# All convolutions in the front, expert rows in regions with their gates, and one attention pipeline whose softmax product runs on VectorE

### What does this kernel compute?

```python
xn = layernorm(x)                                    # 4 x 512 x 512
# attention
q, k, v = split(conv1d(xn, conv_w, taps=3) + conv_b, 3)          # 128 columns each
qh, kh, vh = q @ wq + bq, k @ wk + bk, v @ wv + bv               # 16 heads of 64
p = softmax(where(causal, (qh / 8) @ kh.T, -1e9))                # blocks of 128 tokens
a = ((p @ vh) @ wo + bo) @ proj_w + proj_b
# experts
probs = softmax(xn @ gate_w.T); top2, idx = top_k(probs, 2); top2 /= sum(top2)
y = sum over the two of top2 * ((silu(xn @ w1[e].T) * (xn @ w3[e].T)) @ w2[e].T)
out = x + a + y
```

### What was edited?

The front now convolves all four batches and leaves the attention of batch 0 to the back; the parts of batches 1 to 3 go to DRAM and come back as they are needed. The first expert's weights are loaded while the convolutions run. The router's product is made of 512-column products instead of 128-column ones. Each expert has a region of 2176 rows in DRAM, so a row's place is known before the tile counts are, and each row carries its gate as column 513. In the experts block VectorE empties the output bank, multiplied by the gate and with half of the output bias added, where ScalarE copied it before. The back is one unrolled pipeline of 32 softmax steps of eight heads (four batches, two halves of the heads, four blocks), with three projection products (triples) of the next half in each step while there are any; the inverse row sums are multiplied into the probabilities on VectorE, as before. GpSimd only gathers and adds.

```diff
-            A.pe_proj(pe, 0, lambda n: A.pe_transpose_x(pe, TPB + n, n, xb[:, TPB + n, :], RING2))
-            A.pe_steps(pe, 0, lambda g, when: A.pe_fill(pe, 0, 1, g, when))
-            A.pe_out(pe, 0)
+            def conv(p):
+                u, part = p // PARTS, p % PARTS
+                b, n = u // PROJ, u % PROJ
...
+                for j in range(part * NJ // PARTS, (part + 1) * NJ // PARTS):
+                    tap, c = j // DC, j % DC
+                    last = three_passes(nc, banks[CONV_BANKS[u % 3]][:], cw[:, 0, n, j, :], cw[:, 1, n, j, :],
+                                        xT[b][:, 0, c, tap:tap + LEN], xT[b][:, 1, c, tap:tap + LEN],
+                                        j == 0, j == NJ - 1)
...
+            for i in range(TPB):
+                transpose_x(i)
+            pe.wait_ge(zeroed, 7)
+            for p in range(UNITS * PARTS):
+                if p == 3:
+                    router(0)
...
+                if p == 13:
+                    transpose_logits(3)
+                if p == 17:
+                    ranks()
+                conv(p)
...
+            sp.wait_ge(cw_lo, PROJ)
             for i in range(FIRST):
                 at = slice(PIECE_AT[i], PIECE_AT[i + 1])
                 sp.dma_start(t["first_raw"][:, at], experts[0, :, at]).then_inc(t["first_loaded"], 16)
...
+            def biased_y(n):
+
+                d.wait_ge(y_done, n)
+                d.wait_ge(gate_kept, n)
+                if not isinstance(n, int) or n > 1:
+                    d.wait_ge(y_stored, (n - 1) * 16)
+                v.scalar_tensor_tensor(ysb[:], yP[:], t["tile_gates"][:, bass.ds(n - 1, 1)], t["half_pjb"][:],
+                                       ALU.mult, ALU.add).then_inc(y_copied, 1)
...
+            for st in range(STEPS):
+                n, k = st // 2, st % 2
+                if n + 1 < NT:
+                    gather(n + 1, k)
+                add(n, k)
+                if st in (3, 11):
+                    load_qkv(2 + st // TPB // 2)
...
+            for g in range(STEPS):
+                wo, outs = at_step(g)
+                if g + 3 < STEPS:
+                    scores(g + 3)
+                if outs is not None:
+                    widen(outs)
+                if triple_at(g, 0) is not None:
+                    project(triple_at(g, 0))
+                values(g)
+                if triple_at(g, 1) is not None:
+                    project(triple_at(g, 1))
+                if wo is not None:
+                    mix(wo)
+                if g + 1 < STEPS:
+                    transpose_p(g + 1)
+                if triple_at(g, 2) is not None:
+                    project(triple_at(g, 2))
...
+            def inverse(st):
+                d.wait_ge(p_ready, st + 1)
+                v.reciprocal(rinv[:, st % 2, :], rsum[:, st % 4, :]).then_inc(inv_ready, 1)
+                d.wait_ge(inv_ready, st + 1)
+                v.tensor_tensor(s[:, st % RINGS], s[:, st % RINGS],
+                                rinv[:, st % 2, :].unsqueeze(2).to_broadcast([P, GH, P]), ALU.mult).then_inc(p_scaled, 1)
...
+            for g in range(STEPS):
+                outs = at_step(g)[1]
+                pT_copy(g)
+                if g + 1 < STEPS:
+                    inverse(g + 1)
+                if g:
+                    kv_copy(triple_at(g - 1, 2))
+                if g + 3 < STEPS:
+                    mask_scores(g + 3)
+                kv_copy(triple_at(g, 0))
+                if g + 3 < STEPS:
+                    max_scores(g + 3)
+                if outs is not None:
+                    finish(outs)
+                kv_copy(triple_at(g, 1))
+            finish(NT - 2)
+            finish(NT - 1)
```

More of the change, by code:

```diff
@@ L135, in build @@
         )
[L138 to L143, removed]
@@ L643, in front @@
-def front(nc, t, banks, x, gate, weights, experts, xn_d, xg_d, base_d):
+        base = aligned(nc.sbuf_base)
+        t["base"] = base
+        t["first_raw"] = nc.alloc_sbuf_tensor_at("first_raw", [P, PIECE_AT[FIRST]], F32, offset=base)
+        quarter = [base + 4 * WCOLS * i for i in range(5)]
+        t["quarter"] = quarter
+        hi_quarter, lo_quarter = Placed(nc, quarter[1], quarter[2]), Placed(nc, quarter[3], quarter[4])
+        t["pw"] = hi_quarter("pw", [P, PROJ, 2, H * DH], F32R)
@@ L648, in front @@
+        front(nc, t, banks, x, gate, conv_w, columns, proj_b, experts, xg_d, qkv_d)
+        experts_block(nc, t, banks, x, experts, (wq, wk, wv), bv, wo, proj_w, xg_d, y_d, qkv_d)
+        back(nc, t, banks, x, y_d, qkv_d, out)
+def front(nc, t, banks, x, gate, conv_w, columns, proj_b, experts, xg_d, qkv_d):
     ctx = ExitStack()
     with ctx:
-        def sb(name, shape, dt=F32):
-            return ctx.enter_context(nc.sbuf_tensor(name, shape, dt))
         def sem(name):
             return ctx.enter_context(nc.semaphore(name))
-        ident, slot, gates = t["ident"], t["slot"], t["gates"]
@@ L667, in front @@
-        var, std, rstd, tmp = (sb(n, [P, NT]) for n in ("var", "std", "rstd", "tmp"))
-        less, ones = sb("less", [P, P]), sb("ones", [P, P])
-        lane, eno = sb("lane", [P, 1]), sb("eno", [P, NE])
-        dumps, tails = sb("dumps", [P, NPAD]), sb("tails", [P, SPARE])
-        tileno = sb("tileno", [1, EXPERT_TILES])
-        prob, work, first, second, before, upto = (sb(n, [P, NT, NE]) for n in ("prob", "work", "first", "second", "before", "upto"))
-        col = sb("col", [P, 4, NT])
@@ L674, in front @@
-        need, needi = sb("need", [P, 6, NE]), sb("needi", [P, NE], I32)
-        padf, pads = sb("padf", [P, 3, NPAD]), sb("pads", [P, NPAD], I32)
-        cmp = sb("cmp", [1, EXPERT_TILES, NE - 1])
-        texp, texi = sb("texp", [1, EXPERT_TILES]), sb("texi", [1, EXPERT_TILES], I32)
-        assert nc.sbuf_base >= front_at + 4 * PIECE_AT[FIRST], "the first expert's weights come over buffers in use"
-        A = Attention(nc, ctx, t, banks, weights, "f_", first=True)
-        zrow = nc.alloc_sbuf_tensor_at("zrow", [P, DM], F32, offset=A.pjb_at)
@@ new lines, in front @@
+        cw = rest("cw", [P, 2, PROJ, NJ, W], F32R)
+        xb = rest("xb", [P, NT, ROW])
+        zrow = middle("zrow", [P, ROW])
+        gTf, g128 = middle("gTf", [P, DC, NE]), middle("g128", [P, DC, P], F32R)
+        lT = nc.alloc_sbuf_tensor_at("lT", [2 * NE, 2, LEN], F32, offset=t["shared_at"])
+        stats, mv = rest("stats", [P, NT, 6]), rest("mv", [P, NT, 2])
+        var, std, rstd, tmp = (rest(n, [P, NT]) for n in ("var", "std", "rstd", "tmp"))
+        less, ones = middle("less", [P, P]), middle("ones", [P, P])
@@ new lines, in front @@
+        eno, region = rest("eno", [P, NE]), rest("region", [P, NE])
+        tileno = rest("tileno", [1, EXPERT_TILES])
+        prob, work, first, second, before, upto = (rest(n, [P, NT, NE]) for n in ("prob", "work", "first", "second", "before", "upto"))
+        col = rest("col", [P, 4, NT])
+        need, needi = rest("need", [P, 4, NE]), rest("needi", [P, NE], I32)
+        padrow, padrowi = rest("padrow", [1, NE]), rest("padrowi", [1, NE], I32)
+        cmp, cmpe = rest("cmp", [1, EXPERT_TILES, NE - 1]), rest("cmpe", [1, EXPERT_TILES, NE - 1])
@@ new lines, in front @@
+        texp, texi = rest("texp", [1, EXPERT_TILES]), rest("texi", [1, EXPERT_TILES], I32)
+        trow, over = rest("trow", [1, EXPERT_TILES]), rest("over", [1, EXPERT_TILES])
+        gates, slot = rest("gates", [P, TOPK, NT]), rest("slot", [P, TOPK, NT], I32)
+        logits, rank, total = banks[6], banks[T_BANKS[0]], banks[T_BANKS[1]]
+        x_loaded = [sem(f"x_loaded{g}") for g in range(len(GROUPS))]
+        cw_loaded = [sem(f"cw_loaded{n}") for n in range(PROJ)]
+        gate_loaded, columns_loaded, pjb_loaded = sem("gate_loaded"), sem("columns_loaded"), sem("pjb_loaded")
@@ L799, in transpose_logits @@
                     i = b * TPB + n
[L800 to L801 removed]
+                    last = nc.tensor.transpose(logits[:, i * 2 * NE:(i + 1) * 2 * NE], lT[:, b % 2, n * P:(n + 1) * P],
+                                               ident[0:2 * NE, 0:2 * NE])
                 last.then_inc(logits_done, 1)
[L804 to L810 removed]
@@ L811, in _ @@
-            transpose_logits(BATCH - 1)
-            pe.wait_ge(A.zeroed, 4)
-            pe.wait_ge(A.conv_pieces_lo, TAPS)
-            for n in range(PROJ - 1):
-                A.pe_conv(CONV_BANKS[n], n, range(TAPS * DC))
-            pe.wait_ge(picked_ready, 1)
-            mm(rank[:, 0:NT * NE], less[:], work[:], start=True, stop=False)
-            mm(rank[:, NE:NT * NE], ones[:], upto[:, 0:NT - 1, :], start=False, stop=True)
-            mm(total[:, 0:NE], ones[:], upto[:, NT - 1, :], start=True, stop=True).then_inc(rank_done, 1)
@@ new lines, in _ @@
+            for i in range(TPB):
[4 more added lines that the diff above has]
+                    router(0)
+                if p == 4:
+                    transpose_x(4)
+                    transpose_x(5)
+                if p == 5:
+                    transpose_x(6)
```

(331 more changed lines are left out.)

1066 lines of the change are left out of this document (308 added, 758 removed).

### What did one profiled run look like?

How to read it: one execution, slowest core, us unless ns; L and a number is a source line. 1 busy time by engine, 2 the same in 40 slices (tenths; PEclk the granted TensorE clock), 3 DMA queues, 4 the chain that set the end, 5 groups by cost and what they waited for, 6 DMA issues and landing times. The chain is left out here.

```text
span 994.9 us, 17826 instructions
## 1 busy us (share of the span) xinstructions
PE 924.4 (93%) x5592; PEld 805.9 (81%) x5593; DVE 414.2 (42%) x740; ACT 326.9 (33%) x905; POOL 488.0 (49%) x347
## 2 busy tenths in 40 slices
PE   3699997899999999999999999999979899899877
PEld 2477775899999999999999999999967687677655
DVE  6835883512221222122222212221216864983793
ACT  4315662422221222122212222221215544552483
POOL 3505760570921912909309275450005775776675
PEclk9899999899999999999999999999999999999999
DMA  9303547351531521534314344231005025112311
GB/s 340 107 19 138 202 182 273 125 177 32 170 107 42 171 95 45 179 95 152 125 38 168 103 139 138 67 102 42 22 32 170 22 65 190 42 42 95 117 44 64
DMA packets 41824, 111.35 MB, mean 112 GB/s; under 512 B 4864, under 2 KB 9984, under 8 KB 41792
## 3 DMA queue, kind: packets, MB, share of 16 engines
q1 hardware_dynamic: 22128, 64.52, 19.1%
q0 software_dynamic: 7280, 23.86, 7.1%
q10 hardware_dynamic: 12384, 22.55, 6.9%
HBM read 81.03 MB, written 29.88 MB: 111 GB/s over the span
## 5 line engine op out<-in xcount | busy, mean ns | idle before, releaser
L86 PE MATMUL bank<-whi,xTh 128*128 x624 | 218.8, 351 | 3.5 <-DVE xTl L1319 3.5
L88 PE MATMUL bank<-whi,xTl 128*128 x624 | 215.5, 345 | 0.0
L87 PE MATMUL bank<-wlo,xTh 128*128 x624 | 215.0, 345 | 0.0
L1078 POOL CAST whi<-shared 128x1536 fp32r<-128x1536 f32 (+2 forms) x49 | 67.5, 1378 | 237.3 <-PE bank L1203 197.0
L1314 DVE TENSOR_TENSOR act<-silu,bank 128x384 f32<-128x384 f32 x78 | 43.0, 551 | 301.8 <-PE bank L1190 301.7
L1085 POOL TENSOR_TENSOR wlo<-shared,whi 128x1536 fp32r<-128x1536 f32 (+1 forms) x42 | 150.9, 3593 | 3.4
L1256 ACT ACTIVATE silu<-bank 128x384 f32<-128x384 f32 x78 | 39.4, 505 | 275.1 <-PE bank L88 275.1
L86 PEld LDWEIGHTS bank<-whi,xTh 128*128 128x128 f32 x624 | 118.2, 189 | 6.3 <-issue 4.2
L87 PEld LDWEIGHTS bank<-wlo,xTh 128*128 128x128 f32 x624 | 118.3, 190 | 2.5
L88 PEld LDWEIGHTS bank<-whi,xTl 128*128 128x128 f32 x624 | 117.8, 189 | 0.6
L86 PE MATMUL bank<-whi,aTh 128*128 x234 | 95.4, 408 | 3.0 <-DVE aTh L1329 3.0
(11 more groups left out here) (245 smaller groups left out, 1728.8 us busy)
## 6 DMA issues: line engine op xcount, KB each, us to landing
shared<-in_experts SPq DMA_DIRECT2D x28, 768.0 KB, 4.3
shared<-in_experts SPq DMA_DIRECT2D x14, 832.0 KB, 4.4
xrow<-dispatched_rows ACTq DMA_DIRECT2D x39, 256.0 KB, 2.7
expert_rows<-ysb ACTq DMA_DIRECT2D x39, 256.0 KB, 2.0
xb<-in_x SPq DMA_DIRECT2D x4, 1024.0 KB, 8.2
first_raw<-in_experts SPq DMA_DIRECT2D x4, 768.0 KB, 8.7
res<-in_x SPq DMA_DIRECT2D x12, 256.0 KB, 3.8
out<-res SPq DMA_DIRECT2D x12, 256.0 KB, 2.3
```

Source lines behind the costliest of these rows:

```text
L86: nc.tensor.matmul(out, hi, rhi, start=first, stop=False)
L87: nc.tensor.matmul(out, hi, rlo, start=False, stop=False)
L88: return nc.tensor.matmul(out, lo, rhi, start=False, stop=last)
L1078: return eng.activation(dst, src, ACT.Copy) if eng is nc.scalar else eng.tensor_copy(dst, src)
```

### How long did it take before?

| | |
|---|---|
| median of 3 runs | 1000.91 us (998.48 to 1002.52) |
| span of the profiled execution | 994.9 us |
| TensorE (PE) busy | 924.4 us, 93% |
| VectorE (DVE) busy | 414.2 us, 42% |
| ScalarE (ACT) busy | 326.9 us, 33% |
| GpSimd (POOL) busy | 488.0 us, 49% |
| PE in slices 8 to 29 of 40 | busy 9 tenths in each |
| DVE in the last nine slices | 5 to 9 tenths |

### Did it help?

Slower: a run takes 0.84% more time than it did.

The changed kernel takes 1007.62 us (1006.6 to 1010.22) against 1001.52 us: a ratio of 1.0084, 95% interval 1.0061 to 1.0108. It is slower by 0.8%, and the prediction of 983 us was wrong in direction. The profiled execution spans 1006.8 us, against 994.9. The second difference, 11.9 us, is larger than that of the medians, 6.1 us: the profiled execution of the kernel before lies 3.6 us under its shortest timed run (998.48 us), that of the changed kernel 1.7 us under a run of 1008.5 us, near the middle.

The account below looks back on a forecast made before the run. Three stages set the time: front to near 167 us, experts filling TensorE until about 738, back 257. Savings of 17 + 4 - 1 = 20 us, less 2 for coupling, gave 983 us, between 966 and 1005.

Parts of the forecast that it names:

- The scatter runs beside the convolutions, at no cost: Front: the scatter of rows to DRAM runs beside the convolutions; the sum gave it no time of its own.
- The front ends near 150 us: Front: convolutions about 103 us, transposes and router 21, start 22, routing waits 5; ends near 150 us, 17 us earlier.
- The first expert's weights are loaded early and save 4 us: Start of the experts: the first expert's weights are already there, where TensorE stood for most of 165 to 175 us; 4 us.
- The back gives nothing: 256 us, as long as before: Back: 25 x 7.2 + 7 x 5.8 = 221 us, some 25 until the first step, 10 of tail: 256 us.
- VectorE decides the pace of the back, at 7.2 us a step beside 6.7 us of TensorE: Back: VectorE's work sets each step, about 7.2 us, without projections about 5.8; TensorE estimated at 6.7 us.
- The way to the other side: Back: VectorE and TensorE wait each step, 8.3 us; back grows some 30 us, time near 1012; slower by over 0.5%: 0.17.

### Why was the prediction wrong?

The main cause of the slowdown is the length of the dispatched rows. The change appends the gate to each row as column 513, so that the scatter and the zero rows (written behind each expert's rows) write rows of 2052 bytes. These keep the DMA engines full until about 172 us, from 120 us on mostly at 170 to 270 GB/s, where about 400 GB/s were seen with rows of 2048 or 2112 bytes, and TensorE waits 41.8 us for the experts' first rows. With the rows padded to 528 columns, and nothing left out, the kernel took 982.58 us instead of 1007.62, 25 us less.

- **The scatter runs beside the convolutions, at no cost.** This is the step that failed. The scatter was given no term of its own, as if its transfers cost what they had cost before. Before, it moved 385 GB/s while the engines worked and left them idle half the time; after, 170 GB/s, with zero rows, convolution results and the first expert's weights in the same 70 us. The sum should have asked how long the DMA engines are busy between the routing (93 us) and the end of the convolutions (144 us), and whether a row of 2052 bytes moves like one of 2048.
- **The front ends near 150 us.** For TensorE this was close: the last convolution ends near 144 us, 6 us earlier than estimated. But the front as a stage ends when its rows are in DRAM, and that was the later event, near 172 us.
- **The first expert's weights are loaded early and save 4 us.** The weights were there, and it saved nothing, since the experts need rows and weights both. Even with rows of 528 columns TensorE stands for 15.4 us between the stages, against 5.4 us before; the 4 us of gain were 10 us of loss there. The earlier end of the convolutions made up for about half of this error.
- **The back gives nothing: 256 us, as long as before.** This came out: from the first projection to the end it takes 247.8 us, 248.9 before, with four batches instead of three. (The forecast took 738 us for the end of the experts; their products ran to 743.5 us, so its figure for the back before was some 6 us too long.)
- **VectorE decides the pace of the back, at 7.2 us a step beside 6.7 us of TensorE.** A step was shorter, and neither engine decides alone. The starts of VectorE's copies of the transposed probabilities lie 6.85 us apart from 785.4 to 949.9 us (24 steps). From 780 to 940 us VectorE is busy 148.7 of 160 us, and TensorE 152.5. VectorE's work in a step was set too high: the product by the inverse sums took 1.33 us instead of 1.49, and an operation starts some 0.1 us before the one ahead of it ends.
- **The way to the other side**, a step of 8.3 us because the two engines wait for each other in every step, did not happen. They do wait for each other, but little: from 785 to 950 us VectorE waits 9.2 us for TensorE in 10 waits, and TensorE 6.7 us for VectorE in 13. The time ended on the other side for a reason that stood neither in the sum nor among the rivals.

With that one cost taken away, the kernel with all the rest of the change comes to 982.58 us, where 983 were predicted. What turned the sign was thus a missing term of 25 us. That the rest comes so near is in part luck. The end of the convolutions came 6 us earlier than forecast and the pause behind them was 14 us longer, so that with padded rows the experts start 14 us earlier than before, where 21 were forecast. And the gain depends on what it is set against: 19 us from the first median of the kernel before (1001.52 us), 16 us from the one measured beside the padded kernel (998.56 us), and 11.9 us between the two profiles (994.9 and 983.0 us), where 18 were forecast.

Two rivals were tried and fell. Without the wait between the two passes of the scatter, both passes then carrying the first choice's gates, the last piece was issued 26 us earlier and the time was 1008.25 us. With the first expert's weights loaded behind the scatter the time was 1009.91 us in a single run. In both the DMA engines were full at 160 to 180 GB/s for tens of microseconds, so that the experts' first rows were asked for only 3.5 and 7.5 us earlier, and the time did not fall. This holds for the slow rows: with padded rows the wait between the two passes is still 11.1 us and the scatter's last piece is issued just behind the convolutions, and what that wait costs there was not tried.

Left open: which multiple a row's length must have (2048, 2052 and 2112 bytes were tried and nothing between), and whether the length itself counts or the spacing of the rows in DRAM or in SBUF, which changed with it. How the 25 us divide between the scatter and the zero rows is open too. The zero rows are slow as well: from 130 to 140 us, when by the order of issue they are what the hardware queue (q1) carries, it moved 1.47 MB in 94.2% of the engines' time, 156 GB/s. Nor does a trace show why the same rows move fast at times: from 100 to 110 us, beside the loads of the weights, the scatter's queue moved 0.87 MB in 23.1% of the engines' time, 377 GB/s.

### What carries over to other kernels?

When a change adds a column to rows that are scattered to DRAM, pad the row to a length that a trace shows at the full rate (here 2048 or 2112 bytes, and not 2052), and compare MB moved with the DMA engines' busy share, not the share alone: here a share of 1.0 at 170 GB/s was a sick transfer, and one at 410 GB/s a full one. A stage that ends by a transfer has its own sum: bytes over the rate that rows of that shape had in a trace, set against the compute beside which it is to hide. An early load saves nothing as long as its partner in the same wait is late.

### What did the runs show of the hardware?

Writing rows of 2052 bytes to DRAM ran at 170 GB/s of engine time, rows of 2048 at 385 GB/s, in windows with the scatter almost alone, and rows of 2112 bytes at 380 GB/s where they were three quarters of the traffic; mixed with loads these ran at 393 to 415 GB/s. The number of packets was the same with 2048 and with 2052 bytes (37349 in the program). The slow rate is not fixed by the length alone: beside the weights' loads, from 100 to 120 us, the scatter of rows of 2052 bytes ran at 377 and 338 GB/s of its own engine time. Reading such rows showed no such cost: the 39 loads of 128 rows for the experts took 2.7 us from issue to landing in the median, with 512 columns and with 513 alike.

The Trainium skill, in "DMA: Bandwidth & Descriptors", section Specifications, names 512 bytes as the size from which a transfer runs at line rate, with a read-modify-write below it. Here rows four times as long lost half of the rate, so by this case's traces a length above that size is not enough. The same page, in the section "How a descriptor splits into AXI transactions", says that a read which starts off a 256-byte boundary fetches from the boundary below it, and that the unused bytes still cost. It says this of reads, and here it is writes that are slow. Three of four rows of 2112 bytes start off such a boundary in DRAM too, and they were written at the full rate, so an analogous rule for writes would not tell the two row lengths apart.

In the pause, in which TensorE did nothing from 143.6 to 185.4 us, its granted clock fell to 0.50, which is its level of 1.2 GHz, and the first products of the experts still started 0.32 us apart at 192 us, against 0.17 us at 195 us. So the pause costs a little beyond its length.

```profile
191.98 0.52 PE L65 MATMUL bank<-whi,xTh 128*128 x1
192.30 0.52 PE L66 MATMUL bank<-wlo,xTh 128*128 x1
...
194.71 0.33 PE L65 MATMUL bank<-whi,xTh 128*128 x1
194.88 0.34 PE L66 MATMUL bank<-wlo,xTh 128*128 x1
```
